# Two DMA transposes a step instead of four, and a reordered head and tail, in a fused FFN-attention-FFN kernel

### Which function is being tuned?

```python
x = x + 0.5 * ffn(layernorm(x))
x = x + attn(layernorm(x))
x = x + 0.5 * ffn(layernorm(x))

def attn(x):                       # B=4, T=512, 32 heads and 8 K/V groups of 128
    q, k, v = rope(x @ Wq), rope(x @ Wk), x @ Wv
    scores = einsum("bgrtd,bgsd->bgrts", qg, k) * 128 ** -0.5
    probs = softmax(where(causal, scores, -inf))
    out = einsum("bgrts,bgsd->bgrtd", probs, v)
    return out @ Wo + bo

def ffn(h):                        # 128 slots of keys and values, top 8 by router score
    query = h @ Wq.T
    router = (query @ Wr.T) @ (aux_keys @ Wr.T).T / sqrt(48) + log_rel
    idx = top_k(router, 8)
    w = softmax(query @ aux_keys[idx].T / 8 + log_rel[idx])
    aux = (w @ aux_values[idx]) @ Wvd.T @ Wvu.T
    u = clip(0.5 * log1p(var(h)) / (mean(log1p(var(h))) + 1e-6)
             + 2.5 * sigmoid(gelu(h @ Wu1.T + bu1) @ Wu2.T + bu2), 0, 5)
    gate = sigmoid(gate_w1 * clip((u - 0.5) / 1.5, 0, 1) + gate_bias)
    return h + where(gate < 0.05, 0, gate) * aux
```

### What does the change do?

- The high and low halves of a step lie in one tile of 20 blocks of 128x128. The high half of query tile i and key tile j is block i + 3j, its low half block 7 + 3i + j. Blocks 0 to 12 (all high halves and the low halves of query tiles 0 and 1) are turned by one transpose, blocks 13 to 19 (the low halves of tiles 2 and 3) by a second. The first waits for all four high halves and two low halves. ScalarE and VectorE take the query tiles in the order 0, 1, 2, 3 instead of 3, 2, 0, 1.
- The reciprocal of the row sums is doubled in buffers and scaled by ScalarE, not by VectorE.
- In the head: the last weight's high half, the bias additions of GpSimd, the scaling of x by ScalarE, the factors for it and several small FFN operations stand elsewhere, and ScalarE runs one exponential on a dummy ahead of its first rotary work.
- In the tail: FFN tasks use eight PSUM banks (four more, of scores and output) by an explicit list, in another order; the last output projections take two heads, the last product with V, then one head and one head more; 6 instead of 7 auxiliary tiles pass through ScalarE; the output is stored in six pieces.

```diff
--- before.py
+++ after.py
@@ -28,9 +28,21 @@
 
 SOFF = [896, 1024, 512, 0]
 SBANKS = [[3], [2, 0], [1]]
-ORDER = [3, 2, 0, 1]
-POFF = [0, 256, 768, 1536]
 NP_ = 1280
+NB = 20
+TURNS = [(0, 13), (13, 20)]
+def high(i, j):
+    return i + 3 * j
+def low(i, j):
+    return 7 + 3 * i + j
 
 
 NU = B * G
@@ -93,12 +105,15 @@
 
 
 HEAD = ([("LT", 0, 0, i) for i in range(4)] + [("SCR", 0, 0, 0), ("SCR", 0, 0, 1), ("HID", 0, 0, 0), ("HOUT", 0, 0, 0),
-        ("MEAN", 0, 0, 0), ("ET", 0, 0, 0)] + [("AUX", 0, 0, i) for i in range(4)] + [("LT", 1, 0, i) for i in range(4)])
+        ("ET", 0, 0, 0), ("MEAN", 0, 0, 0)] + [("AUX", 0, 0, i) for i in range(4)] + [("LT", 1, 0, i) for i in range(4)])
 FIRST = [("K", 0, 0, 0), ("Q", 0, 0, 0), ("V", 0, 0, 0), ("Q", 0, 1, 0)]
 LAST = [("O", NU - 2, 2, 0), ("O", NU - 2, 3, 0)] + [("O", NU - 1, i, 0) for i in range(4)]
-TAIL = ([("LT", 2, 3, i) for i in range(4)] + [("HID", 1, 3, 0), ("MEAN", 1, 0, 0), ("SCR", 1, 3, 0), ("SCR", 1, 3, 1),
-        ("HOUT", 1, 3, 0)] + [("AUX", 1, 0, i) for i in range(4)] + [("AUX", 1, 1, 0), ("AUX", 1, 1, 1), ("ET", 1, 3, 0),
-        ("AUX", 1, 1, 2), ("AUX", 1, 1, 3)] + [("AUX", 1, b, i) for b in range(2, 4) for i in range(4)])
+TAIL = ([(("AUX", 1, 0, i), 4 + i) for i in range(4)] + [(("LT", 2, 3, i), i) for i in range(4)]
+        + [(("SCR", 1, 3, 0), 0), (("MEAN", 1, 0, 0), 2), (("HID", 1, 3, 0), 1), (("SCR", 1, 3, 1), 3),
+           (("HOUT", 1, 3, 0), 2), (("AUX", 1, 1, 0), 1), (("AUX", 1, 1, 1), 0), (("ET", 1, 3, 0), 3)]
+        + [(("AUX", 1, n // 4, n % 4), k) for n, k in ((6, 2), (7, 5), (8, 4), (9, 7), (10, 6), (11, 1), (12, 0), (13, 3),
+                                                       (14, 2), (15, 4))])
 
 
 def ring():
@@ -106,12 +121,17 @@
     for s in range(NS):
         n, h = divmod(s, HG)
         out = out + queries_of(n, h) + side(PE_A, PE_B, s) + rest_of(n, h)
-    return out + LAST + TAIL
+    return out + LAST
 
 
 RING = ring()
 BANK = {t: i % 4 for i, t in enumerate(RING)}
 BEFORE = {t: RING[i - 4] if i >= 4 else None for i, t in enumerate(RING)}
+holds = {BANK[t]: t for t in RING[-4:]}
+for t_, k_ in TAIL:
+    BANK[t_] = k_
+    BEFORE[t_] = holds.get(k_, ("ATT", NS - 1, 0, 0))
+    holds[k_] = t_
 
 
 REFILL = {0: [(1, "Q1"), (1, "V"), (-1, "W3")], 1: [(1, "Q2")], 2: [(1, "Q3"), (2, "K"), (0, "W0")],
@@ -163,15 +183,16 @@
         qTh, qTl = sb("qTh", [P, HG, T], BF16), sb("qTl", [P, HG, T], F16)
         t1, t2 = sb("t1", [P, NROPE, T], F32), sb("t2", [P, NROPE, T], F32)
         p = sb("p", [P, 2, NP_], F32)
-        phl = sb("phl", [P, 2, 2 * NP_], F16)
-        pTf = sb("pTf", [P, 2 * 2 * TB * TB * P // 2], F32)
-        pT = pTf[:, :].bitcast(F16).rearrange("p (m k i t) -> p m k i t", m=2, k=2 * TB, i=TB)
+        phl = sb("phl", [P, 2, NB, P], F16)
+        pTf = sb("pTf", [P, NB * P], F32)
+        pT = pTf[:, :].bitcast(F16).rearrange("p (m k t) -> p m k t", m=2, k=NB)
         oTf = sb("oTf", [P, HG * T], F32)
         oTh = oTf[:, :].bitcast(BF16).rearrange("p (m h t) -> p m h t", m=2, h=HG)
         oTl = sb("oTl", [P, 2, HG, T], F16)
         mn, rs, ri = sb("mn", [P, 2, TB], F32), sb("rs", [P, 2, TB], F32), sb("ri", [P, 2, TB], F32)
-        ri0 = sb("ri0", [P, TB], F32)
+        ri0 = sb("ri0", [P, 2, TB], F32)
         ident = sb("ident", [P, P], F32)
+        warm = sb("warm", [P, 1], F32)
         maskw = sb("maskw", [P, T], F32)
         ones = sb("ones", [P, P], F32)
         bob = sb("bob", [P, C], F32)
@@ -248,9 +269,9 @@
         rope_hi, rope_lo = sem("rope_hi"), sem("rope_lo")
         v_hi, v_lo = sem("v_hi"), sem("v_lo")
         s_sc, d_min, a_exp = sem("s_sc"), sem("d_min"), sem("a_exp")
-        d_rec, d_norm = sem("d_rec"), sem("d_norm")
+        d_rec, a_norm = sem("d_rec"), sem("a_norm")
         a_ph, d_pl = sem("a_ph"), sem("d_pl")
-        p_turned = [[sem(f"p_turned{m}{i}") for i in range(TB)] for m in range(2)]
+        p_turned = [[sem(f"p_turned{m}{r}") for r in range(2)] for m in range(2)]
         s_pv, o_hi, o_lo = sem("s_pv"), sem("o_hi"), sem("o_lo")
         o_add = sem("o_add")
 
@@ -258,12 +279,15 @@
         out_v = out.rearrange("(n p) c -> p n c", p=P)
 
         def bank(task):
-            return PJ[:, BANK[task], :]
+            k = BANK[task]
+            if k < 4:
+                return PJ[:, k, :]
+            return SC[:, k - 4, :] if k < 7 else PV[:, :]
 
         def rope_index(kind, n, idx):
             return 5 * n if kind == "K" else 5 * n + idx + 1
 
-        odd = [1, 3, 5, 7, 9, 11, 13]
+        odd = [1, 3, 5, 7, 9, 11]
 
         def odd_tile(f, n):
             return f == 1 and n in odd
@@ -292,6 +316,8 @@
                 return r_lo[a], bb + 1
             if kind == "MEAN":
                 return g_mean[a], 1
+            if kind == "ATT":
+                return o_lo, NS
             n = 4 * bb + i
             if odd_tile(a, n):
                 return r_xa[a], n // 2 + 1
@@ -404,13 +430,13 @@
                     sp.wait_ge(ld_s[kind], 16 * (n - G))
                 sp.dma_start(weight_slot(kind, n), kept_at(kind, n)).then_inc(ld_s[kind], 16)
 
-            def turn(s):
+            def turn(s, r):
                 par = s % 2
-                for k, i in enumerate(ORDER):
-                    w = (i + 1) * P
-                    sp.wait_ge(d_pl, 4 * s + k + 1)
-                    sp.dma_start_transpose(pT[:, par, 0:2 * (i + 1), i, :],
-                                           phl[:, par, POFF[i]:POFF[i] + 2 * w]).then_inc(p_turned[par][i], 16)
+                k0, k1 = TURNS[r]
+                sp.wait_ge(a_ph, 4 * s + 4)
+                sp.wait_ge(d_pl, 4 * s + 2 * r + 2)
+                sp.dma_start_transpose(pT[:, par, k0:k1, :], phl[:, par, k0:k1, :].rearrange("p k t -> p (k t)")
+                                       ).then_inc(p_turned[par][r], 16)
 
             def turn_normal(k, bb, i):
                 both = XF if k == 2 else XT[:, bb % 2, :, :]
@@ -449,15 +475,17 @@
                     if max(MADE_AT[r - NRAW] + 2, 0) == s:
                         raw_load(r)
                 if s:
-                    turn(s - 1)
+                    turn(s - 1, 0)
+                    turn(s - 1, 1)
                 for _, k, bb, i in side(SP_A, SP_B, s):
                     turn_normal(k, bb, i)
-            turn(NS - 1)
-            for c0, c1 in ((0, 4), (4, 8), (8, 12), (12, 14), (14, 16)):
+            turn(NS - 1, 0)
+            turn(NS - 1, 1)
+            for c0, c1 in ((0, 4), (4, 8), (8, 12), (12, 14), (14, 15), (15, 16)):
                 sp.wait_ge(r_xd[1], evens(c1))
                 sp.wait_ge(r_xp[1], c1 - evens(c1))
                 sp.dma_start(out_v[:, c0:c1, :], X[:, c0:c1, :]).then_inc(st_out, 16)
-            sp.wait_ge(st_out, 16 * 5)
+            sp.wait_ge(st_out, 16 * 6)
 
         @block.gpsimd
         def _(pool):
@@ -504,8 +532,6 @@
                 if kind in "QK":
                     rope(kind, n, idx)
             weight_low(6)
-            for i in range(4):
-                add_bias(0, i)
 
             for s in range(NS):
                 n, h = divmod(s, HG)
@@ -519,6 +545,8 @@
                 for kind, m, _, _ in rest_of(n, h):
                     if kind == "K":
                         rope("K", m, 0)
+                if s < TB:
+                    add_bias(0, s)
                 for it in refills(s):
                     if it[0] < G:
                         weight_low(ITEM[it])
@@ -638,10 +666,13 @@
 
             def p_hi(s):
                 par = s % 2
-                act.wait_ge(d_norm, s + 1)
-                for i in ORDER:
+                act.wait_ge(d_rec, s + 1)
+                nc.scalar.mul(ri[:, par, :], ri0[:, par, :], PSCALE).then_inc(a_norm, 1)
+                act.wait_ge(a_norm, s + 1)
+                for i in range(TB):
                     w = (i + 1) * P
-                    nc.scalar.activation(phl[:, par, POFF[i]:POFF[i] + w], p[:, par, SOFF[i]:SOFF[i] + w], ACT.Copy,
+                    nc.scalar.activation(phl[:, par, high(i, 0):high(i, i) + 1:3, :],
+                                         p[:, par, SOFF[i]:SOFF[i] + w].rearrange("p (k t) -> p k t", t=P), ACT.Copy,
                                          scale=ri[:, par, i:i + 1]).then_inc(a_ph, 1)
 
 
@@ -655,23 +686,25 @@
                 turned_hi(0, 0, i)
             act.wait_ge(fs_pe, 8)
             nc.scalar.copy(v2h[:, :], PV[:, :]).then_inc(fs_hi, 1)
+            act.wait_ge(ld_fs, 96)
+            gelu(0, 0)
+            exps_ffn(0, 0)
+            gate_exp(0, 0, 4)
+            weight_high(0)
+            e_hi(0, 0)
+            logs(0)
+            gate_exp(1, 0, 4)
             for i in range(4):
                 base(0, 0, i)
-            act.wait_ge(ld_fs, 96)
-            gelu(0, 0)
-            logs(0)
-            exps_ffn(0, 0)
-            weight_high(0)
-            e_hi(0, 0)
-            gate_exp(0, 0, 4)
             weight_high(1)
-            gate_exp(1, 0, 4)
+            weight_high(2)
```

(127 more changed lines are left out.)

### What does the profiler show before the change?

The page is one execution under the profiler, slowest core; times in us unless marked ns, Lnnn a source line. Parts: engine busy times, 40 slices in busy tenths (PEclk is TensorE's granted clock), DMA queues, the critical chain, the costliest instruction groups (busy, mean ns, idle before and its releaser), DMA issues.

```text
span 1485.6 us, 26028 instructions
## 1 busy us (share of the span) xinstructions
PE 1383.2 (93%) x8818; PEld 779.1 (52%) x8818; DVE 1257.8 (85%) x3107; ACT 879.9 (59%) x2166; POOL 535.7 (36%) x440
## 2 busy tenths in 40 slices
PE   5568999998899999999999999999999999999965
PEld 4334555554555655555555655555555555555533
DVE  6778979999889888989889889889888898788644
ACT  3367676666566666556666666565655666556623
POOL 0375655655542233233422332333423333233102
PEclk9799999999999999999999999999999999999988
DMA  7168867778767565555657665555655676555513
GB/s 230 43 158 208 194 157 174 182 183 200 175 136 160 128 139 133 128 135 125 146 125 159 135 135 129 130 122 135 140 135 132 141 153 149 129 122 123 105 24 114
DMA packets 447570, 210.54 MB, mean 142 GB/s; under 512 B 390192, under 2 KB 391408, under 8 KB 447440
## 3 DMA queue, kind: packets, MB, share of 16 engines
q1 hardware_dynamic: 445328, 204.70, 59.8%
q10 hardware_dynamic: 2112, 4.19, 0.9%
HBM read 90.30 MB, written 25.17 MB: 78 GB/s over the span
## 4 chain that ended last, share of the span: by engine, by line
PE 53%; DVE 25%; ACT 11%; issue 5%; POOL 3%; DMA 2%; SPq 2%; DVEq 0%; ACTq 0%
PE PJ L1143 12%; PE PJ L1144 12%; PE PJ L1145 12%; ACT p L635 6%; DVE phl L958 4%; PE PV L1143 3%; DVE p L947 3%; PE PV L1145 3%; PE PV L1144 3%; PE SC L1314 2%; PE SC L1312 2%; PE SC L1313 2%; DVE t L920 2%; DVE t L919 2%; DVE t L918 2%
## 5 line engine op out<-in xcount | busy, mean ns | idle before, releaser
L495 POOL TENSOR_TENSOR t<-t 128x512 f32<-128x512 f32 x160 | 203.7, 1273 | 692.5 <-DVE t L920 692.4
L635 ACT ACTIVATE p<-p,mn 128x512 f32<-128x512 f32 (+3 forms) x512 | 281.0, 550 | 137.3 <-DVE mn L947 137.0
L958 DVE SCALAR_TENSOR_TENSOR phl<-p,ri,phl 128x512 f16<-128x512 f32 (+3 forms) x512 | 312.0, 632 | 0.0
L644 ACT ACTIVATE phl<-p,ri 128x512 f16<-128x512 f32 (+3 forms) x512 | 244.8, 550 | 17.4 <-DVE ri L1054 13.9
L1143 PE MATMUL PJ<-XT,wsp 128*128 128x512 f16 x640 | 243.1, 380 | 1.6 <-DVE XT L793 1.6
L1144 PE MATMUL PJ<-XT,wsp 128*128 128x512 f16 x640 | 242.8, 379 | 0.0
L1145 PE MATMUL PJ<-XT,wsp 128*128 128x512 f16 x640 | 242.6, 379 | 0.0
L947 DVE CUSTOM_DVE_ANT_0 p<-SC,maskw 128x512 f32<-128x512 f32 (+3 forms) x512 | 219.7, 484 | 2.5
L1143 PE MATMUL PJ<-wosp,oTf 128*128 128x512 bf16 x512 | 194.0, 379 | 1.4 <-DVE oTl L965 1.4
L1144 PE MATMUL PJ<-wosp,oTf 128*128 128x512 f16 x512 | 194.0, 379 | 0.0
L1145 PE MATMUL PJ<-wosp,oTl 128*128 128x512 bf16 x512 | 194.0, 379 | 0.0
(11 more groups left out here) (186 smaller groups left out, 2543.5 us busy)
## 6 DMA issues: line engine op xcount, KB each, us to landing
wsp<-kept SPq DMA_DIRECT2D x144, 256.0 KB, 2.9
wosp<-kept SPq DMA_DIRECT2D x96, 256.0 KB, 3.4
raw<-in_wqkv SPq DMA_DIRECT2D x48, 256.0 KB, 4.8
kept<-wsp SPq DMA_DIRECT2D x48, 256.0 KB, 2.3
raw<-in_wo SPq DMA_DIRECT2D x32, 256.0 KB, 4.8
pTf<-phl SPq DMA_TRANSPOSE x512, 2.9
kept<-wosp SPq DMA_DIRECT2D x32, 256.0 KB, 3.2
X<-in_x ACTq DMA_DIRECT2D x4, 1024.0 KB, 11.1
```

The lines of the kernel that those rows point to most:

```text
L495: nc.gpsimd.tensor_tensor(t1[:, j, :], t1[:, j, :], t2[:, j, :], ALU.add).then_inc(rope_sum, 1)
L635: ins = nc.scalar.activation(pt, pt, ACT.Exp, bias=mn[:, par, i:i + 1], scale=-1.0, accum_out=rs[:, par, i:i + 1])
L644: nc.scalar.activation(phl[:, par, POFF[i]:POFF[i] + w], p[:, par, SOFF[i]:SOFF[i] + w], ACT.Copy, scale=ri[:, par, i:i + 1]).then_inc(a_p ...
L958: nc.vector.scalar_tensor_tensor(out=phl[:, par, POFF[i] + w:POFF[i] + 2 * w], in0=p[:, par, SOFF[i]:SOFF[i] + w], scalar=ri[:, par, i:i + 1],
```

### How fast was the old version?

| | before |
|---|---|
| median time, us | 1487.86 |
| profiled execution: its own time / its span, us | 1487.66 / 1485.6 |
| TensorE (PE) busy, us | 1383.2 (93%) |
| VectorE (DVE) busy, us | 1257.8 (85%) |
| ScalarE (ACT) busy, us | 879.9 (59%) |
| GpSimd (POOL) busy, us | 535.7 (36%) |
| PE idle just ahead of the product with V, us | 39.0 |
| mean granted clock of TensorE | 0.979 |
| DMA transposes of the probability halves | 512, median 2.9 us from issue to landing |

### Did it help?

Run time went down by 1.6%.

The changed kernel takes 1463.9 us (median of 4, 1462.07 to 1467.35) against 1487.57 us before (median of 4). The ratio is 0.9843, with a 95% interval of 0.9822 to 0.9863: 23.7 us less. So every experiment is given by its ratio to the kernel before, and its cost against the changed kernel is the difference of the two savings. Both ratios have an interval of about 0.002 on each side, so their difference, and with it such a cost, is known to about 4 us.

What follows compares the result with a forecast made beforehand. The prediction took TensorE to bound the kernel where the probability halves are turned. Its terms, 11 + 3 for transposes, 3 for the head and 5 for the tail, made 22 us less: 1466 us, between 1452 and 1480 us.

Steps and rivals of the forecast that it cites:

- transpose term: In the attention steps: 11 us off the 22.2 us of TensorE's waits for transposes, 3 us off the earlier 12.3 us.
- TensorE bounds the steps and that its waits for transposes are what can be won: Where probability halves are turned: all TensorE's recorded waiting between 200 and 1380 us, 22.2 us, is for transposes.
- waits which begin with full DMA engines would stay: In the steps: these waits do not shrink, as the blocks moved stay 20; DMA share 0.77 between 200 and 400 us.
- two issues take 2.5 us instead of 5.0 us: On SyncE, each step: transposes at a median 1.26 us each; the last turn can go out up to 2.5 us earlier.
- the head gives 3 us: Ahead of the first steps: GpSimd's four bias additions, 4.9 us, leave the chain; 3 us taken, as VectorE-ScalarE hand-offs bind most.
- the end gives 5 us: After 1420 us: reordering fills at best the 6.3 us wait for the last normalization with auxiliary tiles; 5 us taken.
- moving the scaling to ScalarE changes nothing: In each step: one 128x4 multiplication moves from VectorE to ScalarE, engines that TensorE hides; effect nothing.

### Why the total was right and its parts were not

**Main cause.** The change saved 23.7 us, and half of it comes from the two transposes a step, with the layout, the order of tiles and the scaling that belong to them: 11.8 us (with the four old transposes back the kernel took 1475.5 us, ratio 0.9921 against 0.9843). The other 11.9 us come from the rest of the change together. Undone one at a time, the order of the last two attention steps brings 6.9 us (1470.6 us without it), the eight banks and new order of the tail's FFN 7.2 us (1470.8 us without them), and the head nothing that can be measured (1464.5 us without it, a saving 0.7 us larger). These three add up to 13.4 us, which fits the 11.9 us, since each of them is known to about 4 us.

The prediction had 22 us: 14 for the transposes, 3 for the head and 5 for the tail. That the total came so near was luck, for a head that gave nothing and a transpose term a little too high stood against an end that gave more than twice as much.

**That TensorE bounds the steps and that its waits for transposes are what can be won: right, but the waits shrank less than predicted.** They fell from 22.2 us to 14.3 us between 200 and about 1370 us, and from 12.3 to 11.4 us in the first 160 us, where one wait of 3.4 us ahead of the first product with V is counted in. The prediction took off 11 and 3 us, 14 in all; the waits up to there give 8.8 us, and putting the old transposes back cost 11.8 us, of which the traces show about 4 us behind the 120th of the 128 steps. It said that waits which begin with full DMA engines would stay, and most did: between 200 and 400 us, with a DMA share of 0.77 before and after, the waits for transposes went from 15.1 to 12.8 us, and from 400 to 1360 us, at a share of about 0.6, from 7.1 to 1.5 us.

**That two issues take 2.5 us instead of 5.0 us: too little.** They take 3.2 us: 1.48 us for the 13 blocks and 1.68 us for the 7, in the median, not 1.26 us each. The last issue of a step ended 4.08 us behind the start of the first low half, not 6.10 us: 2.0 us earlier, within the 2.5 us that the prediction allowed. The last landing moved less, from 7.6 to 6.0 us behind that start. That half the issues bring a good part of the gain was tested with the new layout turned by four transposes, the first held until it could start where the two do: the last issue ended at 6.11 us, and the kernel was 7.4 us slower. There is a second way to end the issues early. With four transposes whose first one takes only high halves, issuing starts 3.6 us earlier and ends at 4.60 us, and the waits are 15.2 us, nearly the 14.3 us of the two; this kernel was 5.6 us slower than with two. So the waits in the steps fall when the last turn leaves SyncE earlier. It is not the whole account: with the last issue ending at the same 6.1 us, the held kernel waited 18.7 us and the one with the four old transposes 22.8 us, and which part of the layout, the order or the scaling makes that difference was not tested.

**That the head gives 3 us: not borne out.** GpSimd's four bias additions stood in the chain of waits, and the product with V of the first step did start 2.0 us earlier in the trace. But the additions were only moved to the first four steps, where VectorE is busy 43.9 of 50 us and DMA 0.93 of the time. With the old head put back, the kernel ran as fast (ratio 0.9836 against 0.9843), and its product with V, 3.6 us late in the first step, was 0.9 us late in step 25 and 0.6 us early in step 120. The times alone would still allow a gain of up to 3 us. The start of that first product differs between traces of the same head (83.9 to 85.9 us), so the 2.0 us was no evidence.

**That the end gives 5 us: the step that failed most. It gives 12 to 14 us.** The prediction looked at the FFN's tail only and counted one wait of 6.3 us there as the main prize. It left out that the last attention steps have no later work to hide behind. There TensorE waited 1.6 and 2.8 us for two of the last transposes and 1.4 us for the low half of an output, and the order puts projections that are ready in front of each: with that order undone waits of 2.7 and 1.4 us were back, with only two transposes a step, at a cost of 6.9 us. In the FFN's tail five waits of 16.1 us (the longest for the normalization, the others for the residual, the scores and their exponentials) became three of 9.4 us. Four tiles of auxiliary output that were ready now go first, in banks that were not used there before; the wait for the normalization alone fell from 6.3 to 3.5 us. Undoing the banks, the order of the tasks and the number of tiles that pass through ScalarE together cost 7.2 us; what each of them brings was not tested.

**That moving the scaling to ScalarE changes nothing, as TensorE hides both engines: wrong for the kernel as it was changed.** In the new order of tiles, leaving the scaling on VectorE directly behind the reciprocal made the kernel 16.0 us slower (1481.2 us). That is more than the 11.8 us that transposes, layout, order and scaling bring together: with VectorE's scaling the two transposes were no faster than the four old ones with the same scaling (ratio 0.9948 against 0.9921). So the move is a condition of the gain. With the third low half, 384 wide, between the reciprocal and the scaling, the kernel was 39.6 us slower (1504.8 us). These two kernels give VectorE the same work and differ only in where that low half of 0.6 us stands; its place alone cost 23.6 us. VectorE then waited for ScalarE's exponentials in 86 steps instead of 8, and TensorE's waits in the steps were 40.4 us instead of 16.0 us. What was not seen is that VectorE, 84 to 93% busy in the steps, and ScalarE hand things to each other through a loop (exponentials, reciprocal, scaling, low half and rotary products, GpSimd's sum, the cast of the queries, the next scores). That it is this loop is read from the waits of the engines; how long it is and which link of it has the least room was not isolated. Nor is it settled how the 16.0 us arise: the scaling adds 0.17 us a step, 22 us in 128 steps, to VectorE, so plain work on a nearly full engine is a rival to the loop there. In the old order of tiles the small, 128-wide low half stood between reciprocal and scaling; what VectorE's scaling cost there was not measured.

**The clock.** TensorE's idle time costs more than its length. In the kernel with 1504.8 us the granted clock was 0.97 in stretches from 900 to 1000 us, where the changed kernel has 1.00: it fell to 1.2 GHz for a part of them, behind idle times of TensorE of 2.1 and 2.5 us. The Trainium skill, "TensorE: Matmul & The Clock Gate", "HAM oscillation", describes how waits for DMA throw a kernel's clock back again and again; the rows agree that waits cost clock, though they were shorter here than in the page's example, and for VectorE. Part of what the end of the changed kernel gained is clock too: over the last 66 us it was granted 0.90 instead of 0.85, which makes 3 us by estimate (0.05 of 66 us).

**The fixed cost of small operations.** The scaling of 512 elements, 4 a partition, took 0.17 us on VectorE and 0.20 us on ScalarE, where operations on 512 elements a partition take about 0.7 us on both. The Trainium skill, "VectorE: DVE Perf Modes", "The TRN2 errata", says that operations from SBUF on both engines carry a fixed cost in each instruction; the trace agrees that a 128th of the elements costs far more than a 128th of the time.

### What carries over to other kernels?

When an issuing queue is the last link of a hand-off, look at when its last item leaves, and win there either by fewer items or by letting the ones whose data is ready go first. At the end of a pipeline count each wait by itself: the last steps have no work behind them to hide it, and here ready projections put in front of three waits brought 6.9 us, more than half of what the better transposes brought in all 128 steps. Before calling an operation on a side engine free, follow the hand-offs that it stands in from engine to engine: its place in them can cost time without adding any work, even where each engine has idle time. And when a change has several parts, undo each alone, for a total that comes true says little about its terms.

### What was not expected of the hardware?

A DMA transpose of 2, 4, 6 or 8 blocks occupied SyncE for 1.24 to 1.29 us in the median, whatever its size; one of 13 blocks took 1.48 us. One of 7 blocks took 1.68 us when it was issued 0.1 us behind one of 13 blocks, 1.25 us when it came 0.6 us behind it (in the kernel with 1504.8 us), and 1.23 us as the first of four: so it is not its own size that makes it longer, but what was issued just ahead of it. And a 128x4 multiplication of 0.17 us a step, 22 us in 128 steps, cost 16.0 us of the kernel's time where it stood on VectorE, although TensorE is the engine that is busy 95% of the span.
